# Twenty destinations a window, sixteen buffers, and GpSimd for one of the two one-hots

## What was changed

A window holds twenty destinations instead of ten, so that one window fills a PSUM bank (500 columns) where two shared it; four banks are held instead of eight, and the ring of one-hots has sixteen buffers instead of eight. `place_hot` is built by GpSimd, `key_hot` by VectorE. The keys run from -250 to 249, so that bf16 holds them. Registers are loaded sixteen at a time. The products of the own rows with `W_self[0]`, and the addition of the bias, move from the first layer of `sage_stage` into this stage, one block every 21 steps, in two of the banks that came free.

```diff
-WINDOW = 10
+WINDOW = 20
 WINDOWS = -(-N // WINDOW)
-PAIRS = -(-WINDOWS // 2)
 STEPS = TILES + WINDOWS - 1
...
-def adjacency(nc, m, counts):
+def adjacency(nc, m, counts, w_own, bias):
...
-        RING, LOAD = 8, 8
+        RING, LOAD, HELD, OWN_EVERY = 16, 16, 4, STEPS // BLOCKS
...
+        own_bank = [m.bank[n][0:NB, 0:D] for n in (4, 5)]
...
         @block.gpsimd
...
+            for v in range(STEPS):
+                if v % 4 == 0 and v >= RING:
+                    pool.wait_ge(S("stepped"), v - RING + 4)
+                ins = nc.gpsimd.tensor_scalar(place_hot[v % RING], lanes_16, place[:, v:v + 1], None, ALU.is_equal)
+                if v % 4 == 3:
+                    ins.then_inc(S("place_hot"), 1)
...
         @block.vector
...
-            c = Chain(dve, S("word_steps"), 0, 9)
...
+            c = Chain(dve, S("word_steps"), 0, 4)
+            c.link(nc.vector.tensor_copy(whole, window[0:1, :]))
+            c.link(nc.vector.tensor_scalar(low, whole, HELD - 1, None, ALU.bitwise_and))
+            c.link(nc.vector.tensor_copy(row[2], low))
+            c.link(nc.vector.tensor_scalar(row[2], row[2], 512.0, 4096.0, ALU.mult, ALU.add))
+            c.end()
+            nc.vector.scalar_tensor_tensor(word, window[0:1, :], 4096.0, row[2], ALU.mult, ALU.add).then_inc(S("word"), 1)
...
             for v in range(STEPS):
                 if v % 4 == 0 and v >= RING:
                     dve.wait_ge(S("stepped"), v - RING + 4)
-                nc.vector.tensor_scalar(key_hot[v % RING], numbers_16, key[:, v:v + 1], None, ALU.is_equal)
-                ins = nc.vector.tensor_scalar(place_hot[v % RING], lanes_16, place[:, v:v + 1], None, ALU.is_equal)
+                ins = nc.vector.tensor_scalar(key_hot[v % RING], numbers_16, key[:, v:v + 1], None, ALU.is_equal)
                 if v % 4 == 3:
                     ins.then_inc(S("hot"), 1)
+                t = v // OWN_EVERY
+                if v % OWN_EVERY == OWN_EVERY - 1 and t < BLOCKS:
+                    dve.wait_ge(S("own_rows"), t + 1)
+                    nc.vector.tensor_tensor(of_y(t), own_bank[t % 2], bias, ALU.add).then_inc(S("own_kept"), 1)
...
         @block.scalar
...
-            for n in range(8):
-                nc.scalar.copy(m.bank[n][:, 0:2 * WINDOW * BLOCKS], m.zero[:, :].to_broadcast([128, 2 * WINDOW * BLOCKS])).then_inc(S("freed"), 1)
-            for j in range(PAIRS):
...
+            for w in range(HELD):
+                empty(w)
+            for w in range(WINDOWS):
+                if w % LOAD == 0:
+                    n, at = min(LOAD, WINDOWS - w), w % (2 * LOAD)
+                    act.reg_load(registers[at:at + n], until[:, w:w + n])
+                act.wait_ge(S("stepped"), act.snap(registers[w % (2 * LOAD)]) & 1023)
...
         @block.tensor
...
             for v in range(STEPS):
                 if v % LOAD == 0:
-                    at = v % (2 * LOAD)
-                    pe.reg_load(registers[at:at + LOAD], word[:, v:v + LOAD])
+                    n, at = min(LOAD, STEPS - v), v % (2 * LOAD)
+                    pe.reg_load(registers[at:at + n], word[:, v:v + n])
                 packed = pe.snap(registers[v % (2 * LOAD)])
...
                 pe.wait_ge(S("freed"), (packed >> 12) & 255)
                 if v % 4 == 0:
                     pe.wait_ge(S("hot"), v // 4 + 1)
+                    pe.wait_ge(S("place_hot"), v // 4 + 1)
                 nc.tensor.matmul(m.banks[:, bass.ds(to, WINDOW * BLOCKS)], place_hot[v % RING], key_hot[v % RING], start=False, stop=True,
                                  skip_group_check=True).then_inc(S("stepped"), 1)
+                t = v // OWN_EVERY
+                if v % OWN_EVERY == OWN_EVERY // 2 and t < BLOCKS:
+                    if t >= 2:
+                        pe.wait_ge(S("own_kept"), t - 1)
+                    product(nc, own_bank[t % 2], turned_of(m, t), w_own, S("own_rows"))
...
 # sage_stage, VectorE
-            def entry(t):
-                dve.wait_ge(S("entry_rows"), t + 1)
-                nc.vector.tensor_tensor(of_y(t), m.bank[5][0:NB, 0:D], bias(0), ALU.add).then_inc(S("entered"), 1)
...
 # sage_stage, TensorE
-            def entry(t):
-                if t >= 1:
-                    pe.wait_ge(S("entered"), t)
-                product(nc, m.bank[5][0:NB, 0:D], turned_of(m, t), w_self(0), S("entry_rows"))
...
-                if l == 0 and a == 20 and t + 1 < BLOCKS:
-                    entry(t + 1)
...
-        adjacency(nc, m, counts)
+        adjacency(nc, m, counts, sage_w[:, 3], sage_b[:, 0])
```

More of the change, by code:

```diff
@@ L508, in adjacency @@
         every = m.weights.take(128)
+        place_hot = [m.weights.take(64).bitcast(BF16) for _ in range(RING)]
         over = stage[1][:, 0:len(CUTS) * STEPS].rearrange("p (k v) -> p k v", v=STEPS)
@@ L524, in adjacency, with cuts_of @@
         past, window_number, lanes = take(4), take(4), take(4)
-        until_f, until = take(PAIRS)[0:1], take(PAIRS)[0:1].bitcast(I32)
+        until_f, until = take(WINDOWS)[0:1], take(WINDOWS)[0:1].bitcast(I32)
         take = Arena(m.ht_flat, 4 * 4 * NB).take
-        key_hot = [take(WINDOW * BLOCKS // 2).bitcast(BF16) for _ in range(RING)]
-        place_hot = [take(64).bitcast(BF16) for _ in range(RING)]
+        of_places = Arena(chosen.rearrange("p c v -> p (c v)"), 4 * STEPS).take
+        key_hot = [place_of(WINDOW * BLOCKS // 2).bitcast(BF16) for place_of in (take, of_places) for _ in range(RING // 2)]
         halves = [slice(h * HALF, (h + 1) * HALF) for h in range(2)]
         of_rows = lambda n: rows[:, n]
-        in_words = chosen[0:1].rearrange("p c v -> p (c v)")
-        row = [in_words[:, n * STEPS:(n + 1) * STEPS] for n in range(4)]
+        in_words = stage[0][0:1, 0:3 * STEPS]
+        row = [in_words[:, n * STEPS:(n + 1) * STEPS] for n in range(3)]
+        of_y = lambda t: m.y[:, t * YW:t * YW + D]
+        own_bank = [m.bank[n][0:NB, 0:D] for n in (4, 5)]
         block = ctx.enter_context(nc.Block())
[L535 to L546, removed]
+        def cuts_of(w):
+            found, first, last = [], w * WINDOW, min((w + 1) * WINDOW, N)
+            while first < last:
+                d = first // NB
+                end = min(last, (d + 1) * NB)
+                found.append((d, first - w * WINDOW, end - w * WINDOW, first - d * NB))
+                first = end
             return found
@@ L555, in _ @@
             pool.iota(lanes, pattern=[[128, 4]], base=0, channel_multiplier=1, **exact).then_inc(S("at_step"), 1)
-            pool.iota(numbers, pattern=[[1, WINDOW * BLOCKS]], base=0, channel_multiplier=0, **exact).then_inc(S("numbers"), 1)
-            pool.iota(until_f, pattern=[[2, PAIRS]], base=2, channel_multiplier=0, **exact).then_inc(S("numbers"), 1)
+            pool.iota(numbers, pattern=[[1, WINDOW * BLOCKS]], base=-(WINDOW * BLOCKS // 2), channel_multiplier=0, **exact).then_inc(S("numbers"), 1)
+            pool.iota(until_f, pattern=[[1, WINDOWS]], base=1, channel_multiplier=0, **exact).then_inc(S("numbers"), 1)
+            pool.wait_ge(S("numbers_16"), 2)
+            pool.wait_ge(S("placed"), 2)
+            for v in range(STEPS):
[4 more added lines that the diff above has]
+                    ins.then_inc(S("place_hot"), 1)
         @block.sync
@@ L561, in _ @@
             for d in range(BLOCKS):
-                sp.wait_ge(S("staged"), (d * NB + NB - 1) // (2 * WINDOW) + 1)
+                sp.wait_ge(S("staged"), (d * NB + NB - 1) // WINDOW + 1)
                 sp.dma_start(counts[d].rearrange("n p f -> p n f"), stage[d % 2].rearrange("p (n f) -> p n f", n=PARTS))\
@@ L597, in _ @@
             nc.vector.tensor_copy(lanes_16, m.iota[:, :]).then_inc(S("numbers_16"), 1)
-            nc.vector.tensor_tensor(until_f[:, 0:PAIRS - 1], until_f[:, 0:PAIRS - 1], m.bank[1][0:1, 0:PAIRS - 1], ALU.add).then_inc(S("until_f"), 1)
-            nc.vector.memset(until_f[:, PAIRS - 1:PAIRS], float(STEPS)).then_inc(S("until_f"), 1)
+            nc.vector.tensor_tensor(until_f[:, 0:WINDOWS - 1], until_f[:, 0:WINDOWS - 1], m.bank[1][0:1, 0:WINDOWS - 1], ALU.add).then_inc(S("until_f"), 1)
+            nc.vector.memset(until_f[:, WINDOWS - 1:WINDOWS], float(STEPS)).then_inc(S("until_f"), 1)
             dve.wait_ge(S("until_f"), 2)
@@ L609, in _ @@
                 nc.vector.tensor_scalar(chosen[:, c], tile, lanes[:, c:c + 1], None, ALU.is_equal).then_inc(S("chosen"), 1)
+            whole, low = row[0].bitcast(I32), row[1].bitcast(I32)
+            c = Chain(dve, S("word_steps"), 0, 4)
[5 more added lines that the diff above has]
+            nc.vector.scalar_tensor_tensor(word, window[0:1, :], 4096.0, row[2], ALU.mult, ALU.add).then_inc(S("word"), 1)
             for h, cut in enumerate(halves):
                 dve.wait_ge(S("laid"), h + 1)
-                c = Chain(dve, S("key_steps"), h, 5)
+                c = Chain(dve, S("key_steps"), h, 6)
```

(35 more changed lines are left out.)

## The program it belongs to

```python
h = layernorm(x)
deg = segment_sum(ones, dst, 3125)
for l in range(3):
    agg = segment_sum(h[src], dst, 3125) * inv_deg
    h = h @ W_self[l] + agg @ W_neigh[l] + bias[l]
    if l < 2:
        h = relu(h)
x = x + h
```

## The kernel as it stood

| what | value |
|---|---|
| time, median of 3 runs | 4813.52 us (4805.02 to 4818.07) |
| the profiled execution's own time | 4815.17 us |
| its span in the trace | 4813.4 us |
| PE busy | 4070.0 us (85%), x20635 |
| PEld busy | 3178.7 us (66%) |
| DVE busy | 2438.6 us (51%), x7646 |
| ACT busy | 1052.2 us (22%), x3018 |
| POOL busy | 1819.1 us (38%), x1831 |
| PEclk in the first eight of 40 slices | 8 5 5 5 7 9 9 9 |
| line 706, PE, the steps' products, 704 | 386 ns of one by the model; 142.9 us idle before them |
| line 640, DVE, `key_hot`, 704 | 284 ns of one; 134.3 us idle before them, on PE |
| line 641, DVE, `place_hot` | 248 ns of one |
| line 663, ACT, eviction of 500 columns | 589 ns of one |
| line 669, ACT, clearing of 500 columns | 578 ns of one |

### One profiled run, no edit

How to read it: one execution, slowest core, us unless ns; L and a number is a source line. 1 busy time by engine, 2 the same in 40 slices (tenths; PEclk the granted TensorE clock), 3 DMA queues, 4 the chain that set the end, 5 groups by cost and what they waited for, 6 DMA issues and landing times. The chain is left out here.

```text
span 4813.4 us, 78130 instructions
## 1 busy us (share of the span) xinstructions
PE 4070.0 (85%) x20635; PEld 3178.7 (66%) x20636; DVE 2438.6 (51%) x7646; ACT 1052.2 (22%) x3018; POOL 1819.1 (38%) x1831
## 2 busy tenths in 40 slices
PE   6666899999998988887699999795899998555579
PEld 4111588888887966655588888643777777454555
DVE  6666311111444245544456666467788887454444
ACT  2553000000001540000133333200222222122222
POOL 0000000000001526777644556174555564577750
PEclk8555799999998998999799999897999999777779
DMA  2332344444552244444322333175323332578740
GB/s 61 121 118 84 101 131 132 123 128 126 164 154 86 72 130 130 120 137 135 94 62 70 76 78 86 35 157 123 80 75 82 82 87 60 162 236 251 236 124 22
DMA packets 342686, 545.10 MB, mean 113 GB/s; under 512 B 73324, under 2 KB 221086, under 8 KB 342220
## 3 DMA queue, kind: packets, MB, share of 16 engines
q1 hardware_dynamic: 222456, 292.60, 20.9%
q0 software_dynamic: 87136, 224.77, 17.5%
q10 hardware_dynamic: 32884, 25.17, 1.8%
HBM read 416.38 MB, written 125.82 MB: 113 GB/s over the span
## 5 line engine op out<-in xcount | busy, mean ns | idle before, releaser
L1486 POOL DMA_INDIRECT rows<-table,src_c x784 | 747.8, 954 | 520.8 <-issue 232.3
L2276 POOL DMA_INDIRECT rows<-expert_rows,vectors_t x56 | 54.2, 967 | 1529.2 <-POOLq L71 1459.3
L1486 POOL DMA_INDIRECT rows<-attention_table,src_c x392 | 423.6, 1080 | 328.0 <-PE bank L1678 169.5
L3099 POOL DMA_INDIRECT rows<-table,src_c x392 | 370.6, 945 | 204.2 <-issue 114.3
L1678 PE MATMUL bank<-rows,sel 128*125 x1536 | 421.0, 388 | 26.8 <-SPq L1498 13.3
L706 PE MATMUL bank<-ht 128*128 128x250 bf16 x704 | 272.1, 386 | 142.9 <-DVE ht L641 48.5
L3150 DVE TENSOR_TENSOR_SCAN weights_t<-scratch,weights_t,bank 128x512 f32<-128x512 bf16 x196 | 240.3, 1267 | 256.0 <-PE bank L3182 256.0
L1547 DVE TENSOR_TENSOR y<-bank,y 125x256 f32 (+1 forms) x366 | 155.7, 425 | 398.7 <-PE bank L1678 393.7
L3182 PE MATMUL bank<-ident,rows 128*128 128x128 f32 x784 | 156.5, 365 | 216.4 <-DMA rows<-table,src_c 216.1
L706 PEld LDWEIGHTS bank<-ht 128*128 128x128 bf16 x704 | 73.2, 104 | 342.0 <-issue 342.0
L1678 PEld LDWEIGHTS bank<-rows,sel 128*125 128x125 f32 x1536 | 261.8, 193 | 53.4 <-issue 32.3
(11 more groups left out here) (594 smaller groups left out, 8290.6 us busy)
## 6 DMA issues: line engine op xcount, KB each, us to landing
scanned<-weights_t SPq DMA_DIRECT2D x98, 512.0 KB, 3.8
sel<-edge_counts SPq DMA_DIRECT2D x141, 312.5 KB, 2.9
ht<-edge_counts SPq DMA_DIRECT2D x141, 312.5 KB, 2.9
edge_counts<-weights_t SPq DMA_DIRECT2D x25, 1562.5 KB, 5.6
scratch<-edge_counts SPq DMA_DIRECT2D x93, 312.5 KB, 2.9
scratch<-src_rows SPq DMA_DIRECT2D x98, 256.0 KB
rows<-table,src_c POOLq DMA_INDIRECT x1176, 3.4
scratch<-bars SPq DMA_DIRECT2D x98, 128.0 KB, 4.7
```

Source lines behind the costliest of these rows:

```text
L1486: pool.indirect_dma_start(out=m.rows[:, n * GW:n * GW + table.shape[1]], out_offset=None, in_=table, in_offset=bass.IndirectOffsetOnAxis(a ...
L3099: pool.indirect_dma_start(out=tile(g % RG, s), out_offset=None, in_=table, in_offset=bass.IndirectOffsetOnAxis(ap=m.src_c[:, t:t + 1], axi ...
```

## Expected

The prediction took TensorE to bound the stage's loop at 573 ns a step. Its terms, -89 + 57 + 15 - 18 - 10 = -45 us, were lowered by judgement to -60 us: 4753 us, between 4675 and 4835.

## Measured

The edit saved 1.8% of the run time.

The changed kernel takes 4725.96 us (median of eight runs; 4719.69 to 4727.68) against 4814.76 us before in the same runs (4805.02 to 4818.07): a ratio of 0.9816, 95% interval 0.9805 to 0.9827, which is 89 us less. The profiled execution took 4729.98 us, with a span of 4728.2 us.

The account below looks back on a forecast made before the run.

Parts of the forecast that it names:

- Two charges of the sum: In the stage's loop: 57 us given back for wider products, and about 15 us for the 50 own-row products.
- The first term: In the stage's loop, twenty destinations a window leave 548 steps, removing 156 at 573 ns: 89 us less.
- The second term: In the loop, products of 500 columns cost half of 208 ns more on average, 105 ns for 548 steps: 57 us back.
- the two ways to nothing: The loop's wider product costs nothing if the sequencer's 0.42 us hides it, or if denser work raises the clock.
- the feared slower case: Clock stays 0.50; load, product and registers follow each other: step 0.78 us, loop 428 us, whole about 4830 us; slower overall 0.14.
- GpSimd was to stay beside TensorE's step: In the loop, GpSimd's comparison stays beside TensorE's step if it takes VectorE's 0.25 us, or even twice that.
- The own rows: The 50 own-row products cost about 15 us here and take 18 us off the next stage, 21 at most.
- Shorter preparation: Shorter word-making chain, narrower rows and four banks cleared instead of eight save 10 us.
- The last step of the forecast: From the whole kernel's sum of -45 us, the likeliest was put lower, at -60 us, since unhidden product and low clock must coincide.

## Looking back

### Why the prediction was right, and where its sum was not

The prediction said 4753 us, 60 us faster, between 4675 and 4835; measured were 4726 us, 89 us faster. The direction was right, and so was the main mechanism, fewer steps. Two charges of the sum were not due, and the cost of GpSimd was missing.

The main cause of the gain is the step count. With the window of twenty alone (both one-hots on VectorE, eight buffers, own rows in the next stage) the kernel took 4736.7 us, 78 us less than before: 66 us in the stage's loop and 12 ahead of it, where the preparation is shorter. Sixteen buffers took it to 4719.7 us, and the own rows moved into this stage to 4694.9 us. Then GpSimd's one-hot put 31 us back: 4726 us. -78 - 17 - 25 + 31 = -89 us (the first against the runs of before beside it, the others from one variant to the next; the runs of before differ by 3 us between the sets, so the second may be 14 and the last 28).

- The first term took 156 steps away at 573 ns each, 89 us. It held. At a cadence of 0.418 us 156 steps are 65 us. The stops at register loads, counted beyond that cadence, add up to 91 us in the 704 steps of before and to 72 us in the 548 of the run with the window alone, another 19 us: 84 us together. The other waits grew by 18 us in that run; sixteen buffers gave 10 of these back. In the changed kernel the loop fell only from 403 to 348 us, since a step there costs 347.9 / 548 = 635 ns; with the one-hot back on VectorE and the own rows out of the loop it was 592 ns a step, 324 us.
- The second term gave 57 us back for the wider product, half of its 208 ns. It failed: the width cost nothing. In the changed kernel the weight loads start 0.42 us apart, as with 250 columns. An estimate at one column a cycle puts 500 columns at 500 / 1.2 = 417 ns at the low clock, which just fits into those 0.42 us. Of the two ways to nothing that the prediction named, it is the first, the sequencer's 0.42 us hiding the product: the clock did rise, but in the run with the window and sixteen buffers alone the cadence was 0.418 us where the granted clock was 0.50 as well as where it was 1.0. So the feared slower case, a step of 0.78 us at the low clock, did not come.
- GpSimd was to stay beside TensorE's step if its one-hot took 0.25 us, or even twice that. This failed too, and it is the miss that cost the changed kernel most: the limit of 0.5 us had no row of this operation behind it. The operation takes 0.58 us by its pace while VectorE is idle at the loop's end (ten in 5.82 us) and 0.63 us at the start, where VectorE runs beside it for two thirds of the time (seventeen in 10.71 us). 548 of them make 343 us of a loop of 348 us. With the operation back on VectorE alone the kernel took 4694.9 us, 31.0 us less; with the operation on GpSimd alone in the kernel before, 4847.9 us, 36 us more. VectorE does it in 0.16 us by its pace (from its start to the next operation's, in the kernel before).
- The own rows were charged 15 us here against 18 us off the next stage. The second half held: the next stage's first layer fell from 341.0 to 320.9 us. The first half did not: with both one-hots on VectorE the loop took 322 us with the own rows in it and 324 us without; under GpSimd's pace 348 against 345 us. The move was worth 19 us with GpSimd and 25 us without.
- Shorter preparation was to save 10 us. The first step starts 11.4 us earlier, and 12 to 17 us earlier in the variants with the window of twenty.
- The ring of sixteen had no term in the sum. TensorE bounds the loop of before, as the prediction said, but it also waited there 37 us for VectorE, and sixteen buffers against eight were worth 14 to 17 us.

So misses of opposite sign partly cancelled: 57 and 15 us charged for what cost nothing and no gain counted for the ring, against 31 us not charged for GpSimd. The last step of the forecast, from the sum of -45 to -60 us, was a judgement that happened to go the right way. The forecast lay 29 us too high, and that it lay no further off is partly luck.

The Trainium skill, in "GPSIMD Engine Reference", section 3.1, says that "use DVE for elementwise" stays the rule, and gives 1.8 cycles an element as the best case, at 1.2 GHz. An estimate from the Trainium skill's figure for the 128 columns alone is 128 x 1.8 / 1.2 = 192 ns; for the dispatch of an instruction on GpSimd that section has no time. The trace agrees with the rule: 0.58 to 0.63 us, 3.6 to 3.9 times VectorE's 0.16 us. The ratio of 1.96 that the same section of the Trainium skill measures is for another operation, the addition of two f32 tensors of 2,048 columns, and does not carry over to this one.

What stays open: whether GpSimd's longer operations come from VectorE working beside it. Over the whole loop of the changed kernel the median from one operation to the next is 0.58 us where VectorE is idle (182 of them) and 0.65 us where VectorE is busy throughout (216), but this shows only that both go together. Open too are why some register loads take 3 to 4 us and others 1.6 us, and what holding four banks instead of eight costs: in the loop of before TensorE waited 25 us for cleared banks, in those with four banks 21 to 34 us, so no added wait shows, and no run varied the banks alone.

### What to carry to other kernels

When a stage is paced by the issue of small steps with addresses from registers, make the steps fewer and wider up to the time that the issue takes anyway. Here the width was free up to the 500 columns that were tried, and products that need no register went in beside the steps for nothing. Moving an operation to an idle engine needs that engine's own price for it, at this size: an engine that was idle before can set the pace after, and here it took back 31 of the some 120 us (89 + 31) that the rest of the change gives. Time such a part alone, since the whole looked like a plain success.

### What the runs showed of the hardware that was not expected

- A GpSimd `tensor_scalar` with an operand per partition, on 128x128 bf16, takes 0.58 to 0.63 us by its pace, though in the kernel before its one iota of 128x128 in f32 is recorded at 237 ns (a single record, and spans on GpSimd are rough).
- TensorE's steps with an address out of a register start 0.42 us apart at 250 and at 500 columns, and with 500 at a granted clock of 0.50 as at one of 1.0. Behind the own rows, which need no register, some came closer: four weight loads started within 0.63 us at the shortest, and at the shortest within 1.25 us in the runs without own rows in the loop. That fits the own rows' costing nothing there, and was not tried by itself.
- Loading eight registers stops the weight loads for about 1.07 us, sixteen for 1.6 us; a share of the loads (15 of 69 with eight, about a third of the 34 with sixteen) takes 2.1 to 2.3 us and 3 to 4 us instead.
- The granted clock of this stretch followed the work: 0.50 with 250 columns a step, 0.68 to 0.75 with 500, 0.84 with the own rows in f32 beside them, without GpSimd in each case. The loop's time hardly followed the clock: with sixteen buffers and 500 columns it took 321 us at 0.68, 324 us at 0.75 and 322 us at 0.84.
